# Local attention: GpSimd sums the two parts of the rotated keys, TensorE turns one tile instead of two

## The edit

The second part of GpSimd's work on a tile gets a fifth instruction: it waits for its own products, adds `t2` to `t1` for the keys in place, and reports on a new semaphore. TensorE waits for that semaphore and turns the sum in eight transposes.

```diff
             def turn_qk(g, tt, c):
-                t1, t2 = t1s[tt % 2], t2s[tt % 2]
+                t1 = t1s[tt % 2]
...
                 if c == 2:
-                    pe.wait_ge(t2_ready, nth(g, 2 * TILES, 2 * tt + 1) + 3)
-                    pe.wait_ge(t1_ready, nth(g, 2 * TILES, 2 * tt + 1) + 3)
+                    pe.wait_ge(k_rotated, nth(g, TILES, tt))
                 for j in range(4):
...
-                    if c < 2:
-                        last = pe.transpose(o, t1[:, cols], ident[:])
-                        continue
-                    pe.matmul(o, t1[:, cols], ident[:], start=True, stop=False, is_transpose=True)
-                    last = pe.matmul(o, t2[:, cols], ident[:], start=False, stop=True, is_transpose=True)
+                    last = pe.transpose(o, t1[:, cols], ident[:])
                 last.then_inc(turned, 1)
...
                     pool.tensor_tensor(heads(t1), heads(raws[par]), cosine, ALU.mult).then_inc(t1_ready, 1)
+                wait_alone(pool, t2_ready, nth(g, 2 * TILES, 2 * tt + 1) + 3)
+                wait_alone(pool, t1_ready, nth(g, 2 * TILES, 2 * tt + 1) + 3)
+                part = slice(INNER, 2 * INNER)
+                pool.tensor_tensor(t1[:, part], t1[:, part], t2[:, part], ALU.add).then_inc(k_rotated, 1)
```

More of the change, by code:

```diff
@@ L208, in program @@
         q_rotated = sem("q_rotated")
+        k_rotated = sem("k_rotated")
         turned = sem("turned")
```

## The program it belongs to

```python
def attn_layer(x, Wqkv, qs, ksc, Wo):
    q, k, v = split(x @ Wqkv)                # 16 heads of 64 each
    q = l2norm(q) * qs
    k = l2norm(k) * ksc
    q = q * cos * scale + rotate_half(q) * sin * scale
    k = k * cos * inv + rotate_half(k) * sin * inv      # inv = 1 / scale
    out = local_attention(q, k, v)           # windows of 32, softmax over 64 keys
    return out @ Wo

for i in range(6):
    x = attn_layer(shift_tokens(x), ...) + x
    x = ffn_layer(shift_tokens(x), ...) + x
```

## The kernel as it stood

| what | value |
| --- | --- |
| median of three runs | 6019.99 us |
| profiled execution, its span | 6015.7 us |
| PE busy in the span | 4693.8 us (78%) |
| DVE, ACT busy | 4249.3 us (71%), 4238.6 us (70%) |
| POOL busy | 2640.4 us (44%) |
| POOL L1089 and L1092, four products of a tile, mean of one | 2837 to 2860 ns |
| DVE L959, softmax normalisation, 128x1024, mean | 2254 ns |
| DVE L975, scaling to unit length, 128x1024, mean | 1236 ns |

### One profiled run, no edit

One profiled execution on the slowest core, in us unless ns is written; L12 is line 12 of the kernel. 1 busy time (PEld: TensorE's weight loads), 2 busy tenths in 40 slices (PEclk: granted clock), 3 DMA queues, 4 the chain that ended last, 5 costly groups with the idle time before them and its releaser, 6 DMA issues. The chain is left out here.

```text
span 6015.7 us, 173669 instructions
## 1 busy us (share of the span) xinstructions
PE 4693.8 (78%) x67664; PEld 2987.3 (50%) x67664; DVE 4249.3 (71%) x6571; ACT 4238.6 (70%) x8543; POOL 2640.4 (44%) x1155
## 2 busy tenths in 40 slices
PE   1000089999999999987676689999999999969888
PEld 0000056666666666652222356666666666635454
DVE  6777777777777777756565567777777777756666
ACT  4444267777777777746888767777777777748778
POOL 0000065656555556622444466555656666501330
PEclk6555599999999999986666699999999999989999
DMA  1000022222222222210000022222222222200000
GB/s 52 0 0 0 14 67 58 65 63 64 55 68 56 71 56 68 59 37 1 1 0 0 12 56 66 62 65 60 65 60 62 66 63 65 55 22 2 4 3 8
DMA packets 181342, 248.33 MB, mean 41 GB/s; under 512 B 52077, under 2 KB 80233, under 8 KB 180073
## 3 DMA queue, kind: packets, MB, share of 16 engines
q1 hardware_dynamic: 176264, 221.95, 14.8%
q10 hardware_dynamic: 4320, 15.73, 0.9%
HBM read 43.50 MB, written 5.24 MB: 8 GB/s over the span
## 5 line engine op out<-in xcount | busy, mean ns | idle before, releaser
L402 PE MATMUL PS<-arena 128*128 128x512 f32 x2304 | 1197.6, 617 | 28.7 <-ACT arena L766 18.6
L1089 POOL TENSOR_TENSOR lns<-arena 128x1024 f32<-128x1024 f32 x192 | 544.7, 2837 | 1006.1 <-DVE arena L975 711.5
L1089 POOL TENSOR_TENSOR arena<-arena 128x1024 f32<-128x1024 f32 x192 | 549.1, 2860 | 461.8 <-DVE arena L975 461.8
L964 DVE TENSOR_REDUCE arena<-arena 128x32 f32<-128x2048 f32 x192 | 439.0, 2287 | 424.4 <-ACT arena L766 424.4
L461 PEld LDWEIGHTS PS<-arena 64*64 64x64 f32 x24576 | 494.0, 136 | 199.6 <-issue 198.8
L1486 PE MATMUL PS<-arena 128*128 128x512 f32 x8 | 5.4, 838 | 701.2 <-DVE arena L1415 701.2
L1092 POOL TENSOR_TENSOR arena<-arena 128x1024 f32<-128x1024 f32 x192 | 548.2, 2855 | 0.0
L1092 POOL TENSOR_TENSOR lnc<-arena 128x1024 f32<-128x1024 f32 x192 | 547.4, 2851 | 0.0
L461 PE MATMUL PS<-arena 64*64 64x32 f32 x24576 | 524.0, 223 | 10.5 <-issue 9.6
L2489 POOL TENSOR_TENSOR arena<-arena 128x1024 f32<-128x1024 f32 x128 | 297.0, 2359 | 467.9 <-ACT arena L2320 467.9
L402 PEld LDWEIGHTS PS<-arena 128*128 128x128 f32 x2304 | 376.6, 192 | 250.1 <-issue 110.7
(11 more groups left out here) (277 smaller groups left out, 10761.0 us busy)
## 6 DMA issues: line engine op xcount, KB each, us to landing
arena<-arena SPq DMA_DIRECT2D x2880, 64.0 KB, 2.0
arena<-in_L_ffn_Wqkv ACTq DMA_DIRECT2D x30, 512.0 KB, 4.1
arena<-in_L_ffn_Wo SPq DMA_DIRECT2D x48, 128.0 KB
scratch<-arena SPq DMA_DIRECT2D x4, 1024.0 KB, 4.8
arena<-scratch SPq DMA_DIRECT2D x4, 1024.0 KB, 8.0
arena<-in_L_ffn_W SPq DMA_DIRECT2D x12, 341.0 KB, 3.0
arena<-in_L_ffn_Wqkv SPq DMA_DIRECT2D x6, 512.0 KB, 5.0
arena<-in_ffn_scales SPq DMA_DIRECT2D x12, 128.0 KB, 2.9
```

Of the source, the lines that this page charges most:

```text
L402: pe.matmul(PS[:, QKV + bank, :], xs[uu % 2][:, par * P:(par + 1) * P], w, start=True, stop=True).then_inc(qkv_ready, 1)
L964: dve.tensor_reduce(nrm[:, 3, :], h3(sq), AX_X, ALU.add).then_inc(norm2_own, 1)
L1089: pool.tensor_tensor(halves(heads(t2)), halves(heads(raws[par]))[:, :, ::-1, :], sine, ALU.mult)\
```

## Measured

Run time stayed within half a per cent, up by 0.47%.

The changed kernel takes 6048.58 us (median of four runs, 6041.17 to 6052.24), against 6018.06 us for the kernel before in the same comparison: a ratio of 1.0047, 95% interval 1.0035 to 1.0059. It is slower by about half a per cent, where 1.9% less was forecast.

A forecast was written before the change was run, and what follows sets the result against it. TensorE, 95% busy, was taken to bound the attention. Removing eight matmuls a tile saves at most 168 us (6020 to 5852); with about 0.6 us a tile, 115 us, it predicted 5905 us, between 5845 and 5970.

The forecast's parts named there:

- 0.6 us of the 0.87 us a tile at the end: Attention tiles: eight key-turning matmuls removed save TensorE 0.87 us a tile; about 0.6 us expected to come out, 115 us.
- 0.11 us a matmul: TensorE's turns of the keys: a pair takes 0.22 us, so each matmul removed saves about 0.11 us.
- TensorE sets the pace: Attention: TensorE is busy 1420.93 of 1500 us, 95%, at a granted clock of 0.99, so it bounds the time.
- the mask as the place where the time would get lost: Before the scores: an earlier TensorE waits for ScalarE's mask beyond 0.36 us; about 0.4 us a tile would give 77 us.
- a key sum that comes 3 us later is still early: GpSimd's added 128x1024 sum, 2.4 to 3.3 us, fits a 4.84 us idle gap before TensorE turns the keys.
- strongest way to the other side: GpSimd's sum makes VectorE wait 1.0 us a tile, costing 195 us, about 6050 us; chance of slower 0.08.

## Afterwards

### Why the prediction was wrong

The prediction was 5905 us, between 5845 and 5970, with 0.83 for faster; the kernel became slower, 6048.58 us against 6018.06, a ratio of 1.0047 (1.0035 to 1.0059). The sum on GpSimd, which the forecast charged with nothing, took back most or all of what the removed turns gave, and the place of TensorE's code made the kernel slower than before. Three runs take the difference apart, in per cent of the time before: one turn of the keys with the sum cut to 16 columns, the code moved by idle transposes, is 0.69% faster (5975.73 us); the whole sum adds 0.72% (6018.39 us); and the place of the changed kernel's code adds 0.44% (6048.58 us). That is -42 + 43 + 27 = 28 us. The idle transposes take some 19 us themselves, in both of the runs with moved code; without them it would be, by estimate, -61 + 43 + 46.

In what follows a tile is 128 tokens, a body four tiles; the attention is called twice, with 96 tiles each, and a call is timed from its first exponential to its last.

**The main cause that it is slower than before: where packets of TensorE's code end.** The prediction took matmuls away without asking where the rest would lie. TensorE's program comes in packets of 256 instructions (8.77 MB, 535 packets, 136,807 records of TensorE). The change shortened two tiles to 1280 instructions, five packets exactly, so that the border between packets returns to the same place; in the first attention call it fell late in the scores of every second tile. After 100 to 126 of the 128 short matmuls TensorE waited 20 times for 1.5 to 3.0 us, 36.8 us in all (10 times and 17.4 us before the change). Near 16 of 21 such waits (those 20 and the one of the second call) a stretch at 1.2 GHz of the granted clock began, from 0.7 us before to 2.0 us after the wait's end, and the first call spent 118 us at that level, against 57 us before. With 36 idle transposes ahead of the first call and 92 ahead of the second, which move the first call's code by 72 instructions and the second's by a whole packet, the waits in the first call fell to one, its time at 1.2 GHz to 40 us, the call from 1850.4 to 1793.5 us and the kernel to 6018.39 us; with 106 ahead of the second call alone, 19 such waits came into that call, which went from 1783.9 to 1848.4 us, and the kernel to 6115.72 us. The page "Runtime: NRT & Kernel Launch" of the Trainium skill, section "Instruction fetch mechanics", says that code is refilled in blocks of 16 KiB or 256 instructions, and that crossing a block's border is mostly hidden. The trace agrees with the size (8.77 MB in 535 packets) and not with the second part: hidden in the second call, not where a run of short instructions fills nearly a whole block.

**The step that put 0.6 us of the 0.87 us a tile at the end, 115 us.** What was removed was sized rightly, 0.11 us a matmul; what came out of it wasn't. 168 us were taken off TensorE and 42 us came out with the sum cut short, 0.22 us a tile (61 and 0.32 without the idle transposes, by estimate). In the second call tiles 0 and 2 of a body didn't move by more than 0.02 us (16.27 to 16.25, 17.13 to 17.13), tiles 1 and 3 by 0.36 and 0.38. A busy share of 95% was read as "TensorE sets the pace", but by the kernel TensorE and ScalarE pass two pairs of PSUM banks to and fro, and with half the turns TensorE stands, in the changed kernel's tile 1, 0.04 us behind the end of one ScalarE copy and 0.14 us behind the end of the mask. That this is what holds back the rest of the 0.87 us is read from the traces; no run lifts it. The prediction named the mask as the place where the time would get lost; that was only part of it: with the mask cut in half the changed kernel gained 31 us and the kernel before 22 us, and TensorE's waits for the copies ahead of the mask stayed at 0.68 and 0.56 us. Some of the 42 us may be luck as well: the kernel before has ten border waits in the first call, the one with the short sum one. In the second call, where both have two, the gain is 13 us (1795.3 to 1782.6); but there the kernel with the short sum spent 38 us at 1.2 GHz and the kernel before 10, and by the medians of the tiles it is 0.76 us a body, 18 us a call.

**The step that a key sum that comes 3 us later is still early, with no cost put on it.** It is early for TensorE, and no trace shows TensorE waiting for it. It costs 43 us all the same, and 46 us when added to the kernel before with TensorE's work kept (6064.06 us). The prediction had this as its strongest way to the other side, VectorE held up by GpSimd, at 1.0 us a tile or 195 us; the mechanism was right and the size wrong, and that it named about 6050 us for this way, close to the 6048.58 measured, is luck. It bites in one tile of four: VectorE's 128x32 maximum takes 0.77 us instead of 0.18 and ends 0.04 us after GpSimd's sum, and all that hangs on it, up to a projection of the FFN that TensorE waits for, comes 0.59 us later. In tile 1 it is the scalings to unit length that take longer (a mean of 1.60 us against 1.22 with the short sum, in the second call), and the tile is no longer for it, 20.83 us in both. The page "SBUF — State Buffer" of the Trainium skill, section "Who interferes with whom", says that VectorE, in a mode that uses two ports, contends with GpSimd for a shared pair, that the first to issue has the pair for its whole instruction, and that the other one blocks; the trace agrees with the blocking, with an end 0.04 us after the sum's, and no run here shows in which mode the maximum ran.

What stays open: how the 43 us of the sum divide. Some 0.5 us in each of 48 bodies is 24 us, and the two calls together differ by 28 us between the runs with the whole and the short sum; the rest lies outside these stretches and may be chance of one profile. Nor is the clock's part known: in the two calls together the runs with the sum spent more time at 1.2 GHz, 95 us against 59 with the short sum, and 93 when it was added to the kernel before against 68 without it.

### What to carry to other kernels

A busy share says how full an engine is, not that its work is on the path: before taking work off an engine at 95%, look at what its next step waits for, and see whether the second-busiest engine ends its own unbroken stretch just ahead of it. When an engine executes thousands of short instructions, count them too: a loop body that comes out as a whole number of code packets puts every border in the same place, and a few idle instructions ahead of the loop tell whether that is what a change has cost. A free gap on GpSimd isn't free for VectorE: list what VectorE does during the new instruction, and which of it somebody waits for.

### What was not expected of the hardware

TensorE's code loading shows in the time of a kernel that keeps it 95% busy: in the changed kernel TensorE went on 2.2 to 2.6 us after a packet of 256 instructions had started, and 128 matmuls with their weight loads use one up in 1.9 us. Moving the first call's code by 72 instructions and the second's by a whole packet changed the kernel by 0.44%, and moving the second call's by 212 changed it by 1.2% (1.0165 against 1.0047), in which the 106 idle transposes that moved it are some 14 us, or 0.2%.
